# A four-layer graph network on one core: loaded selection matrices, identity turns in the gaps, an earlier output and weights in halves

**Trace summary.** One profiled execution on the slowest core, in us unless ns is written; L12 is line 12 of the kernel. 1 busy time (PEld: TensorE's weight loads), 2 busy tenths in 40 slices (PEclk: granted clock), 3 DMA queues, 4 the chain that ended last, 5 costly groups with the idle time before them and its releaser, 6 DMA issues.

```text
span 3856.8 us, 52431 instructions
## 1 busy us (share of the span) xinstructions
PE 3631.0 (94%) x17105; PEld 2864.4 (74%) x17105; DVE 2870.9 (74%) x5644; ACT 2201.7 (57%) x3594; POOL 1500.9 (39%) x1747
## 2 busy tenths in 40 slices
PE   6899998999999998899989889998998998999999
PEld 5788876777777774587568648886886786887887
DVE  7666657999999977744954597876776776887777
ACT  4677775655655656544844576764443444665454
POOL 3343104665656646201600252222223565664222
PEclk9999999999999999999999999999999998999999
DMA  3243332222222217323312336663334564333333
GB/s 117 63 122 117 103 122 79 88 87 87 86 88 89 92 67 246 126 98 106 86 70 98 105 83 198 218 213 104 109 108 131 152 182 140 109 108 109 105 109 104
DMA packets 253824, 445.92 MB, mean 116 GB/s; under 512 B 63170, under 2 KB 63426, under 8 KB 253554
## 3 DMA queue, kind: packets, MB, share of 16 engines
q1 hardware_dynamic: 195314, 339.36, 25.8%
q0 software_dynamic: 58240, 103.18, 10.3%
HBM read 287.71 MB, written 238.31 MB: 136 GB/s over the span
## 4 chain that ended last, share of the span: by engine, by line
PE 80%; DVE 8%; issue 4%; DMA 3%; POOL 3%; ACT 2%; SPq 0%; POOLq 0%; ACTq 0%; DVEq 0%
PE acc L626 18%; PE acc L628 18%; PE acc L627 18%; PE tps L633 6%; DVE st_all L1605 3%; DVE kept L1514 2%; PE acc L808 2%; PE acc L810 2%; PE acc L809 2%; PE acc L1434 2%; POOL rr L618 1%; PE yps L1504 1%; PE yps L1508 1%; PE yps L1507 1%; DMA rr<-table,slot_src 1%
## 5 line engine op out<-in xcount | busy, mean ns | idle before, releaser
L626 PE MATMUL acc<-w_hi,kz_lo 128*128 128x512 f32 x2212 | 905.9, 410 | 27.4 <-DVE kz_lo L1524 27.4
L628 PE MATMUL acc<-w_hi,kz_hi 128*128 128x512 f32 x2212 | 871.0, 394 | 0.0
L627 PE MATMUL acc<-w_lo,kz_hi 128*128 128x512 f32 x2212 | 868.9, 393 | 0.0
L618 POOL DMA_INDIRECT rr<-table,slot_src x395 | 407.4, 1031 | 882.3 <-issue 560.3
L1529 ACT ACTIVATE kz_hi<-tps 128x512 fp32r<-128x512 f32 x395 | 236.0, 597 | 606.4 <-PE tps L633 606.3
L626 PEld LDWEIGHTS acc<-w_hi,kz_lo 128*128 128x128 f32 x2212 | 420.5, 190 | 103.3 <-issue 27.2
L628 PEld LDWEIGHTS acc<-w_hi,kz_hi 128*128 128x128 f32 x2212 | 419.1, 189 | 93.0
L627 PEld LDWEIGHTS acc<-w_lo,kz_hi 128*128 128x128 f32 x2212 | 421.3, 190 | 76.6
L1514 DVE SCALAR_TENSOR_TENSOR kept<-yps,dinv,kept 128x512 f32<-128x512 f32 x474 | 353.3, 745 | 93.6 <-PE yps L1508 48.0
L633 PEld LDWEIGHTS tps<-ident,kept 128*128 128x128 f32 x1580 | 198.3, 142 | 169.1 <-DVE kept L1514 92.2
L1504 PE MATMUL yps<-rr,sel 128*128 128x512 f32 x474 | 266.7, 646 | 41.3 <-DMA rr<-table,slot_src 31.4
(11 more groups left out here) (289 smaller groups left out, 8745.6 us busy)
## 6 DMA issues: line engine op xcount, KB each, us to landing
table<-tb SPq DMA_DIRECT2D x316, 256.0 KB, 3.4
table<-kept SPq DMA_DIRECT2D x158, 256.0 KB, 2.0
x_d<-y_buf SPq DMA_DIRECT2D x79, 256.0 KB, 3.4
table<-tb_buf SPq DMA_DIRECT2D x79, 256.0 KB, 3.5
kept<-table SPq DMA_DIRECT2D x79, 256.0 KB, 4.3
rr<-x_d SPq DMA_DIRECT2D x79, 256.0 KB, 2.9
x_d<-kept SPq DMA_DIRECT2D x79, 256.0 KB, 3.2
x_in<-x_d SPq DMA_DIRECT2D x79, 256.0 KB, 3.0
```

The costliest lines, as they stand in the source:

```text
L618: return pool.indirect_dma_start(dest, None, table[:, :], bass.IndirectOffsetOnAxis(ap=col, axis=0), bounds_check=table.shape[0] - 1, oob_ ...
L626: pe.matmul(y, lo[:, cs], wh[:, w_at + c, :], start=open_ and c == 0, stop=False)
L627: pe.matmul(y, hi[:, cs], wl[:, w_at + c, :], start=False, stop=False)
L628: last = pe.matmul(y, hi[:, cs], wh[:, w_at + c, :], start=False, stop=close and c == KC - 1)
```

**Timings so far.**

- median of 3 runs: 3859.53 us (3854.95 to 3889.15)
- profiled execution: 3858.47 us
- its span: 3856.8 us
- mean granted clock: 0.973
- TensorE matmuls busy: 3631.0 us (94%)
- VectorE busy: 2870.9 us (74%)
- ScalarE busy: 2201.7 us (57%)
- GpSimd busy: 1500.9 us (39%)

**Task.**

```python
def layer1(x):                      # src, dst have one self loop per node added
    for l in range(3):
        h = x @ W[l].T
        agg = segment_sum(h[src] * norm[:, None], dst) + b[l]
        x = relu(gamma[l] * (agg - mean(agg)) * rsqrt(var(agg) + 1e-5) + beta[l])
    return x

def layer2(x):
    h = relu(gcn(x, W1, b1))        # gcn: segment_sum((x @ W)[row] * norm, col) + b
    h = relu(gcn(h, W2, b2))
    return gcn(h, W3, b3)

def layer3(f):
    neigh = segment_sum(f[src], dst) / maximum(deg, 1)
    return relu(concatenate([f, neigh]) @ W + b)
```

**Change tried.** The node stage stores each selection matrix to DRAM. A1 and A2 load them back, four tiles at a time, in place of building them on VectorE. In G2 and G3, VectorE does `own_out` before the selection and the row split of a later tile. The first half of G4's weights is loaded at the end of G3, the second half after it as before. In ten places between stages TensorE does 40 to 120 transposes of the identity matrix into `yps[0]`, 908 in all.

```diff
+    same_d = scratch("same_d", [P, NTT * P])
+        same4 = sb("same4", [P, 2, 4 * P], F32, same_area)

+        def keep_warm(pe, n):
+            for i in range(n):
+                pe.transpose(yps[0][:, i % 4 * P:(i % 4 + 1) * P], ident[:, :], ident[:, :])

 # node_sync
             for b in range(NT + 5):
+                if b < NT:
+                    sp.wait_ge(*at("Nsel", b + 1))
+                    sp.dma_start(same_d[:, b * P:(b + 1) * P], nsel[:, b % 2, :]).then_inc(S(f"Nnsput{b % 2}"), 16)
 # node_select
                 dve.wait_ge(*at("Nm3", t - 1))
+                dve.wait_ge(*at_dma("Nnsput", t - 2, 2))

+        def same_load(sp, p_, q):
+            if q >= 2:
+                sp.wait_ge(*at(p_ + "ks", 4 * q - 4))
+            n = min(4, NT - 4 * q) * P
+            sp.dma_start(same4[:, q % 2, 0:n], same_d[:, 4 * q * P:4 * q * P + n]).then_inc(S(f"{p_}ksame{q % 2}"), 16)

 # summed
-            pe.wait_ge(*at(p_ + "ksel", t + 1))
+            if p_ in ("A1", "A2"):
+                pe.wait_ge(*at_dma(p_ + "ksame", t // 4, 2))
+            else:
+                pe.wait_ge(*at(p_ + "ksel", t + 1))
...
-                pe.matmul(y, sel[:, t % 2, :], rr5[:, t % 5, :], start=True, stop=True).then_inc(S(p_ + "ks"), 1)
+                pe.matmul(y, same, rr5[:, t % 5, :], start=True, stop=True).then_inc(S(p_ + "ks"), 1)
 # agg_sync
+            else:
+                for q in range(2, NQ):
+                    same_load(sp, p_, q)
 # agg_vector
-            select(dve, p_, 0)
+            if l == 0:
+                select(dve, p_, 0)
             for t in range(NT + 8):
-                if t + 1 < NT:
+                if l == 0 and t + 1 < NT:
                     select(dve, p_, t + 1)
 # dense_sync
+            sp.wait_ge(*at(f"A{l - 1}ks", NT))
+            same_load(sp, f"A{l}", 0)
+            same_load(sp, f"A{l}", 1)
 # gcn_sync, at t == NT - 3
+                    sp.wait_ge(*at(p_ + "ks", NT))
+                    if p_ == "G2":
+                        sp.dma_start(raw[:, :, :], chunks(a[L2 + "W3"])).then_inc(S("G3wl"), 16)
+                    else:
+                        sp.dma_start(raw[:, 0:2, :], chunks(a[L3 + "W"][D:D + 2 * P, :])).then_inc(S("G4wl"), 16)
 # gcn_vector
-                if 4 <= t + 4 < NT:
-                    select(dve, p_, t + 4)
-                    rows_lo(dve, p_, t + 4)
                 if t >= 1:
                     ...
                         own_out(dve, p_, t - 1, b_row[:, :])
+                if 4 <= t + 4 < NT:
+                    select(dve, p_, t + 4)
+                    rows_lo(dve, p_, t + 4)
 # last_norm_sync
-            sp.dma_start(raw[:, :, :], chunks(a[L3 + "W"][D:2 * D, :])).then_inc(S("G4wl"), 16)
+            sp.wait_ge(*at("G4wl", 16))
+            sp.dma_start(raw[:, 2:4, :], chunks(a[L3 + "W"][D + 2 * P:2 * D, :])).then_inc(S("G4wl"), 16)
 # last_norm_scalar
-            split_raw(act, "G4", "G3kmm", NT, raw)
-            act.wait_ge(*at("G4wlo", KC))
+            split_raw(act, "G4", "G3kmm", NT, raw, 2)
+            act.wait_ge(*at("G4wl", 32))
+            split_hi(act, "G4", w_hi, raw, 2, 2)
+            act.wait_ge(*at("G4wlo", 2))
 # wide_tensor
             node_end(pe)
+            keep_warm(pe, 100)
             agg_tensor(pe, 0, is_crowded)
+            keep_warm(pe, 120)
             dense_tensor(pe, 1)
+            keep_warm(pe, 64)
             agg_tensor(pe, 1, is_crowded)
+            keep_warm(pe, 120)
             dense_tensor(pe, 2)
+            keep_warm(pe, 64)
             agg_tensor(pe, 2, is_crowded)
+            keep_warm(pe, 104)
             third_tensor(pe)
+            keep_warm(pe, 104)
             gcn_tensor(pe, "G2", is_crowded)
+            keep_warm(pe, 88)
             gcn_tensor(pe, "G3", is_crowded)
+            keep_warm(pe, 104)
             last_norm_tensor(pe, is_crowded)
+            keep_warm(pe, 40)
             sage_node_tensor(pe, is_crowded)
```

More of the change, by code:

```diff
@@ L234, in build @@
         bn_beta = sb("bn_beta", [P, KC], F32, raw_area)
+        same_area = ExitStack()
+        same4 = sb("same4", [P, 2, 4 * P], F32, same_area)
+        same_area.close()
         h_in = sb("h_in", [P, 2, D], F32, raw_area)
@@ L302, in build @@
         for w_ in ("G1", "G2", "G3", "G4", "F"):
-            plan(w_, "wl", 16)
+            plan(w_, "wl", 32 if w_ == "G4" else 16)
             plan(w_, "whi", KC)
@@ L318, in build @@
         plan_ring("N", "ntput", NT, 2)
+        plan_ring("N", "nsput", NT, 2)
         for p_ in ("A0", "A1", "A2"):
@@ L323, in build @@
                 plan_ring(p_, "kown", NT, 5)
-            for name, total in (("ksel", NT), ("ks", NT), ("kscale", NT), ("kmix", NT), ("kt", NT), ("kev", NT),
+            if p_ == "A0":
+                plan(p_, "ksel", NT)
+            else:
+                plan_ring(p_, "ksame", NQ, 2)
+            for name, total in (("ks", NT), ("kscale", NT), ("kmix", NT), ("kt", NT), ("kev", NT),
                                 ("kst", KC * (NQ + 1)), ("bn", KC + 6), ("bnp", 1), ("bnl", 48), ("zeroed", 1)):
@@ L1464, in node_end @@
             landed(eng, "Nntput", NT, 2)
+            landed(eng, "Nnsput", NT, 2)
         def group(q):
@@ L1502, in summed @@
             if p_ in ("A0", "A1", "A2"):
+                same = sel[:, t % 2, :] if p_ == "A0" else same4[:, t // 4 % 2, t % 4 * P:(t % 4 + 1) * P]
                 pe.wait_ge(*at_dma(p_ + "kg", t, 5))
-                pe.matmul(y, sel[:, t % 2, :], rr5[:, t % 5, :], start=True, stop=True).then_inc(S(p_ + "ks"), 1)
+                pe.matmul(y, same, rr5[:, t % 5, :], start=True, stop=True).then_inc(S(p_ + "ks"), 1)
             else:
@@ L1537, in dense, with split_raw @@
                 .then_inc(S(p_ + "kmm"), 1)
-        def split_raw(act, key, before, n_before, source):
+        def split_raw(act, key, before, n_before, source, n=KC):
             act.wait_ge(*at(before, n_before))
             act.wait_ge(*at(key + "wl", 16))
-            split_hi(act, key, w_hi, source, 0, KC)
+            split_hi(act, key, w_hi, source, 0, n)
         def agg_sync(sp, l):
@@ L1839, in gcn_sync @@
                     sp.dma_start(x2_in[:, t % 2, :], rows_of(x2_d, t + 2)).then_inc(S(f"G3xl2{t % 2}"), 16)
-                if p_ == "G2" and t == NT - 3:
-                    sp.wait_ge(*at("G2ks", NT))
-                    sp.dma_start(raw[:, :, :], chunks(a[L2 + "W3"])).then_inc(S("G3wl"), 16)
+                if t == NT - 3:
+                    sp.wait_ge(*at(p_ + "ks", NT))
+                    if p_ == "G2":
+                        sp.dma_start(raw[:, :, :], chunks(a[L2 + "W3"])).then_inc(S("G3wl"), 16)
+                    else:
+                        sp.dma_start(raw[:, 0:2, :], chunks(a[L3 + "W"][D:D + 2 * P, :])).then_inc(S("G4wl"), 16)
         def gcn_pool(pool, p_, is_crowded):
```

**Effect.** New time over old: 0.9844, so faster.

The changed kernel takes 3803.38 us (median of 4 runs, 3800.7 to 3808.55) beside 3857.24 us for the kernel before on the same chip (3854.53 to 3889.15). The medians differ by 54 us, a quotient of 0.986; the ratio of the executions, which counts the long one of 3889.15 us as well, is 0.9844, with a 95% interval of 0.9804 to 0.9885.

What follows compares the result with a forecast made beforehand. The prediction gave sum passes, gcn products and gaps different limits, pricing each separately. Savings of 16, 22, 12 and 3 us sum to 53 us; allowing for slight filler overrun, it forecast 3812 us, range 3782 to 3846.

Steps and rivals of the forecast that it cites:

- The third product: G3, early 127 us: moving the output ahead of the row split returns nearly all 12.7 us of TensorE idle, 12 us.
- The fillers: Ten gaps between stages: avoiding TensorE's lower clock, about 3.4 us per start, gains 22 us of a possible 34.
- the short waits behind a filler: After filled gaps: short waits and data hold some starts, so 22 us was taken of a possible 34.
- The fear that identity turns would not hold the clock: Ten gaps: half-speed turns overrun about 7 us each, costing 70 us, giving 3899 us; chance of slower overall 0.08.
- The loaded matrices: A1 and A2: without selection on VectorE, pace falls from 1.45 to 1.30 to 1.36 us a tile, 16 us.
- The load of the fourth weights (G4) in two halves: Before G4: the load is 5.57 us on the chain; with half early, about 3 us go.

**Why the prediction was right on the total and wrong in three of its terms.**

The forecast was 3812 us (3782 to 3846), made from four terms with a sum of 53 us. Measured were 3803.38 us, 54 us less than before. The total was right since the misses of its terms, about 12 us in either direction, cancelled each other, which is luck.

To add the parts up, one profiled execution of each kernel is counted from the start of the node stage's last selection matrix to the end. This leaves out the first stages, where the traces differ by 1 to 3 us without a reason in the change:

| kernel | last node selection to end | less than before |
|---|---|---|
| before | 2444.9 us | |
| output ahead of the row split, alone | 2423.8 us | 21.1 us |
| loaded selection matrices, alone | 2425.4 us | 19.5 us |
| identity turns, alone | 2432.8 us | 12.1 us |
| the whole change | 2392.6 us | 52.3 us |
| the whole change with the old order put back | 2423.3 us | 21.6 us |

The three parts alone make 52.7 us, beside 52.3 us for the whole. That this fits so well is partly chance: loaded matrices and turns would make 31.6 us together, and with the old order put back the kernel gained 21.6 us. A second trace of the kernel before gave 2448.2 us. So the sum holds to about 10 us, and what the halved weights gave cannot be read from it.

**The main cause** is the order in the third gcn product (G3) together with the loaded matrices in two sum passes (A1 and A2), with 21.1 and 19.5 of the 52.3 us. With VectorE's output ahead of the selection and the row split, and nothing else changed, the kernel took 3834.34 us, ratio 0.9889 (0.983 to 0.9947); with that order undone in the changed kernel, 3834.77 us in place of 3803.38 us. With the loaded matrices alone it took 3838.43 us, ratio 0.992 (0.9883 to 0.9958).

**The third product was forecast at 12 us and gave 21 us.** The mechanism was right: a loop through own-row load, late gather, row split and output, and with the output moved ahead G3 went from 303.0 to 283.2 us. The size came from TensorE's idle time in the early window, 127 less 114.3 us. The step that failed was to take this idle time for the whole loss. The work in the window was slower as well: 531 matmuls were busy for 114.3 us, 0.215 us each, where after the change 628 were busy for 127 us, 0.202 us each. A turn behind a wait of 1.12 us took 0.66 us in place of 0.60 us, and the granted clock was 0.97; how much each of the two cost was not measured. The count of matmuls tells the loss: 97 fewer of 628 in 127 us, about 20 us. The Trainium skill, "Trainium Kernel Development and Optimization", Performance Expectations, calls matmul busy time a bad metric for how close a kernel is to roofline, because matmuls are pipelined. The trace agrees that it misleads, here on the size of a stall: 12.7 us of idle time against 20 us of missing work.

**The fillers, 908 turns of the identity matrix in ten gaps, were forecast at 22 us and gave 12 us.** That is by the trace of the kernel with the turns alone; over all its executions the gain is not clear of noise (ratio 0.9967, 0.9927 to 1.0007). The forecast put a start at the lower clock at 3.4 us and took 22 of the 34 us of ten starts. Where a filler held the clock, the size was near that: in the second dense product of layer 1 (D2) the clock of the first ten microseconds went from 0.66 to 1.00, and from the first normalization to the last store of the table it took 220.5 us in place of 223.4 us, 2.9 us of the 3.4 us read from the window. The step that failed was to count two thirds of the ten gaps' worth: the short waits behind a filler were named in the forecast, but they cost more starts than it allowed for. In the second gcn product (G2) the turns ended 1.02 us ahead of the data, waits of 0.84 and 0.94 us followed, and the clock was at its lower level again when the products began (0.67 in the first ten microseconds). With turns put in the waits after the first two sums, and 112 in place of 104 ahead of them, it stayed at 1.00, and the third sum came 2 us earlier. The starts of the product before it (G1) and of the fourth weights' product (G4) were at 0.66 and 0.60 too. The fear that identity turns would not hold the clock was unfounded: 120 of them took 13.26 us before D2, which began at 1.00.

**The loaded matrices were forecast at 16 us and gave 19.5 us.** Most tiles of A1 and A2 took 1.30 us in place of 1.45 us, the good end of the range of 1.30 to 1.36 us that was forecast. With the pauses counted, 55 steady tiles took 1.35 and 1.32 us each with the loaded matrices alone, in place of 1.47 and 1.49 us. Loading and storing cost nothing that shows: the node stage's last selection matrix began at 1409.7 us with the stores and at 1411.9 us without.

**The load of the fourth weights (G4) in two halves was forecast at 3 us and gave about 1 us at most.** From G3's last output to the end it took 614.2 us before, 613.4 us with the turns alone and 612.2 us with the whole change. The halves did come earlier, but TensorE was in a filler of 104 turns until 3200.45 us, 2.7 us after the row split was done. With 72 turns, in one run, the first sum of G4 began 9.3 us after the filler's start, in place of 11.3 us, and that stretch took 610.1 us. So one part of the change ate the gain of another; the step that failed was to price both as if alone. The halves were not run alone.

**What stays open.** Executions with the old order spread over 36 to 41 us (before, loaded matrices alone, turns alone, old order put back: 10 or more each), those with the new order over 5 to 8 us (4 each). That fits a loop that lasts differently long from one execution to the next, but no long execution was traced, so where it loses its time was not shown. Putting the old order back cost 30.7 us by the trace and 31 us by the medians, not 21 us; 22.1 us of it are in G3, and why the rest lies mostly in earlier stages was not shown. Nor was it tried what of the 21 us is the loop alone and what is the split's slower pace beside GpSimd's addition.

**What to carry to other kernels.**

Size a stall by the work that a stretch lacks (matmuls in it against the same stretch undisturbed), not by the engine's idle time. Where a slow stage repeats every few tiles, look for a loop of buffers and in-order queues, and move the step that frees a buffer ahead of steps that wait for something else. Fillers must cover the short waits behind the gap too, and must end before the data comes: one that ended 2.7 us late cost most of what a better load gave.

**What the runs showed of the hardware that was not expected.**

In the kernel before, VectorE's row split took 1.63 us where it began 0.20 us into an own-row addition on GpSimd, and 0.68 us elsewhere. With the new order the selection, at best 0.27 us, stands beside that addition, and its median in G3 is 0.98 us. VectorE's and GpSimd's timeline in the changed G3:

```profile
2981.86 1.29 POOL L1897 TENSOR_TENSOR x_in<-x_in,b_row 128x512 f32<-128x512 f32 x1 [0.75 <-DMA x_in<-x_d]
2982.32 0.91 DVE L1508 TENSOR_SCALAR sel_r<-iota_row,slot_node 128x128 fp32r<-128x128 f32 x1
2983.15 0.68 DVE L1519 TENSOR_TENSOR rr_lo<-rr,rr_hi 128x512 fp32r<-128x512 f32 x1
```

The selection ends at 2983.23 us, just after the addition (2983.15 us): VectorE's operation lasted until GpSimd's was done. The Trainium skill, "SBUF — State Buffer", section "SBUF: two separate sides", has VectorE and GpSimd share a port pair that the one that starts first holds for its whole instruction, where VectorE's operation runs in a 2-port mode or has two SBUF inputs beside a GpSimd operation that reads SBUF. This trace agrees, with 0.91 us in place of 0.27 us; in which mode the selection ran, no run shows.

The clock fell in gaps far shorter than those that the fillers were made for. After a filler, G3 kept it with waits of 0.48, 0.84 and 0.94 us, and lost it, in the kernel with more turns before G2, behind a wait of 1.85 us: the next turn took 1.12 us in place of 0.66 us. What a filler is worth thus seems to hang on when a gather lands in that execution.
